# Mask rows written first on GpSimd, the copy of the query rows cut in two, and a schedule planned from other durations

## What was changed

GpSimd writes `ident` and `minus_half`, then the mask rows, and the other constants (`constants()`) only after the first chunk's `a_rstd`. SyncE places the mask rows ahead of the x loads of chunks 2 to 4, which so come after a wait for the rows. The copies are cut differently: key rows of tiles 1 to 3, query rows of tiles 1 to 4, key rows of tiles 4 to 7, and, as a scheduled step `fill` behind tile 3's last load, query rows of tiles 5 to 7. The planner gets other delays for DMAs and loads, doubled durations for TensorE in the first two chunks, other start times and other priorities, and so gives other orders on all engines. The diff (most of the priorities left out):

```diff
@@ -57,7 +57,9 @@
 
 
 HOP, OWN_HOP = 0.13, 0.06
-DMA_LAG = dict(save=2.6, load=2.8, max_rows=2.3, store=2.0)
+DMA_LAG = dict(fill=6.0, save=2.6, load=3.6, max_rows=2.5, store=2.0)
+SAVE_LAG = [2.3, 2.4, 4.2, 4.6, 4.3]
+COLD = 2
 PE_LAG = 0.17
 OVERLAP = dict(DVE=0.06, ACT=0.08, Pool=0.03, PE=0.0, SP=0.0)
 MODE_CHANGE = 0.1
@@ -69,32 +71,32 @@
 FACTOR_STEPS, WEIGHT_STEPS, SPLIT_STEPS = EXP_TERMS + 2, 13, 4
 BIAS_STEPS, MAX_STEPS = 5, 4
 
-WEIGHTS_AT, WT_AT, TANH_AT, VALUES_AT = 4.7, 7.6, 5.1, 4.9
-X_AT = [3.8, 5.9, 8.3, 9.0, 10.2]
-URGENT = [52.1, 57.2, 75.5, 0.8, 29.1]
-URGENT_WEIGHTS = 139.7
-URGENT_LAST = [-18.2, 101.5, 39.5, -36.4, 103.0]
-URGENT_TILES = [34.9, -85.6, 0.0, 62.9, -39.5, 6.1, -59.7, -43.7]
+WEIGHTS_AT, WT_AT, TANH_AT, VALUES_AT = 5.4, 10.0, 5.6, 5.2
+X_AT = [4.2, 6.6, 9.3, 10.0, 11.0]
+URGENT = [259.4, 187.0, 237.2, 59.1, 83.4]
+URGENT_WEIGHTS = 638.6
+URGENT_LAST = [2.6, 29.5, 215.4, -220.1, -116.4]
+URGENT_TILES = [196.0, -21.4, 36.6, 101.0, 64.6, 52.2, -94.4, 14.8]
 ENGINES_AT = dict(DVE=3.3, Pool=3.9, PE=3.6, ACT=3.9, SP=9.0)
 
 FIRST_CHUNKS = [(0, 1), (1, 1), (2, 2), (4, 2), (6, 2)]
 FIRST_ON_ACT, LAST_ON_ACT = (2, 3, 4), (0, 1, 2)
 ATTENTION = [0, 1, 2, 3, 5, 6, 7, 4]
 LAST_CHUNKS = [(0, 2), (2, 2), (5, 1), (6, 2), (4, 1)]
-SOONER = {"a_aggr": 2.2, "a_amax": -23.5, "a_exponent": 103.9, "a_floor": 22.0, "a_inv": -4.5, "a_nmr": -60.0,
...
+SOONER = {"a_aggr": -10.4, "a_amax": -49.0, "a_exponent": -4.2, "a_floor": 41.3, "a_inv": -35.1, "a_nmr": 6.6,
...
 
 
 class Plan:
@@ -139,6 +141,8 @@
     def chain(self, steps, n, size, after, least=0.0):
         held = None
         for name, engine, fixed, each, use in steps:
+            if engine == "PE" and name[0] in "ab" and n < COLD:
+                fixed, each = 2.0 * fixed, 2.0 * each
             after = [self.step(name, n, engine, fixed + each * size, after, use, held if use == FREE else None, least)]
             if use == TAKE:
                 held = after[0]
@@ -242,6 +246,9 @@
             self.chain(steps, c, n, [("o_norm", i) for i in range(i0, i0 + n)])
             for name, *_ in steps:
                 self.nodes[name, c]["urgent"] = URGENT_LAST[c]
+        self.nodes["a_rstd", 0]["time"] += 2.2
+        self.step("fill", 0, "SP", 0.62, [("load", (self.per_batch - 1, PARTS))])
+        self.also("products", (self.attention[self.per_batch], 0), ("fill", 0))
         for name, node in self.nodes:
             if name in ("load", "products", "top", "split", "maxT", "maxT_copy", "max_rows", "scores", "exp", "pv", "o_copy",
                         "back", "o_recip", "o_norm"):
@@ -267,6 +274,8 @@
 
         def lag(node, follower):
             engine = nodes[node]["engine"]
+            if node[0] == "save":
+                return SAVE_LAG[node[1]]
             if engine == "SP":
                 return DMA_LAG[node[0]]
             if engine == "PE":
@@ -448,8 +457,8 @@
         consts_set, deltas_loaded, ffn_w_loaded, weights_loaded, bias_loaded = [
             ctx.enter_context(nc.semaphore(n))
             for n in ("consts_set", "deltas_loaded", "ffn_w_loaded", "weights_loaded", "bias_loaded")]
-        tanh_done, filled, later_set, later_placed = [ctx.enter_context(nc.semaphore(n)) for n in (
-            "tanh_done", "filled", "later_set", "later_placed")]
+        tanh_done, filled, late_filled, later_set, later_placed = [ctx.enter_context(nc.semaphore(n)) for n in (
+            "tanh_done", "filled", "late_filled", "later_set", "later_placed")]
 
         x_loaded, saved = [[ctx.enter_context(nc.semaphore(f"{name}{c}")) for c in range(len(plan.first))]
                            for name in ("x_loaded", "saved")]
@@ -497,19 +506,23 @@
                 sp.dma_start(w_nat[:, n, :], w.rearrange("(h d) i -> d h i", d=DH)).then_inc(weights_loaded, 16)
             for n, w in enumerate((wv_dram, wo_dram)):
                 sp.dma_start(w_nat[:, 2 + n, :], w).then_inc(weights_loaded, 16)
+            sp.wait_ge(later_set, 4 + 2 * ORDERED)
+            for stack, rows in ((k_stack, later_k), (q_stack, later_q)):
+                sp.dma_start(stack[PARTS_ROWS:ALL_ROWS, 0],
+                             rows[PARTS_ROWS:ALL_ROWS, :].unsqueeze(1).to_broadcast([ALL_ROWS - PARTS_ROWS, H, P]))\
+                    .then_inc(later_placed, 16)
             for c, (i0, n) in enumerate(plan.first[2:], 2):
                 sp.dma_start(x_in[:, i0:i0 + n, :], x_tiles[:, i0:i0 + n, :]).then_inc(x_loaded[c], 16)
 
-            sp.wait_ge(later_set, 4 + 2 * ORDERED)
-            for stack, rows in ((k_stack, later_k), (q_stack, later_q)):
-                sp.dma_start(stack[PARTS_ROWS:ALL_ROWS, 0], rows[PARTS_ROWS:ALL_ROWS, :].unsqueeze(1).to_broadcast([ALL_ROWS - PARTS_ROWS, H, P]))\
-                    .then_inc(later_placed, 16)
+            def fill(stack, tiles, source=0):
+                return sp.dma_start(stack[PARTS_ROWS:ALL_ROWS, tiles].rearrange("r i h t -> r i (h t)"),
+                                    stack[PARTS_ROWS:ALL_ROWS, source].rearrange("r h t -> r (h t)").unsqueeze(1)
+                                    .to_broadcast([ALL_ROWS - PARTS_ROWS, tiles.stop - tiles.start, H * P]))
+
             sp.wait_ge(later_placed, 2 * 16)
-            for stack in (k_stack, q_stack):
-                k = stack.shape[1] - 1
-                sp.dma_start(stack[PARTS_ROWS:ALL_ROWS, 1:].rearrange("r i h t -> r i (h t)"),
-                             stack[PARTS_ROWS:ALL_ROWS, 0].rearrange("r h t -> r (h t)").unsqueeze(1)
-                             .to_broadcast([ALL_ROWS - PARTS_ROWS, k, H * P])).then_inc(filled, 16)
+            fill(k_stack, slice(1, NT)).then_inc(filled, 16)
+            fill(q_stack, slice(1, NT + 1)).then_inc(filled, 16)
+            fill(k_stack, slice(NT, TILES)).then_inc(filled, 16)
 
             for step, n in plan.steps_of("SP"):
                 if step == "save":
@@ -529,10 +542,14 @@
                         part_rows = slice((part - 1) * PARTS * DH, part * PARTS * DH)
                         sp.dma_start(k_stack[part_rows, i].rearrange("r h t -> r (h t)"),
                                      scratch[i, 1].rearrange("n (d h) t -> d n (h t)", d=DH)).then_inc(k_loaded[i], 16)
+                elif step == "fill":
+                    fill(q_stack, slice(NT + 1, TILES), NT).then_inc(late_filled, 16)
                 elif step == "max_rows":
                     sp.wait_ge(*after("maxT_copy", n))
                     sp.wait_ge(later_placed, 2 * 16)
-                    sp.wait_ge(filled, 2 * 16)
+                    sp.wait_ge(filled, 3 * 16)
+                    if n >= NT:
+                        sp.wait_ge(late_filled, 16)
                     sp.dma_start(q_stack[PARTS_ROWS:PARTS_ROWS + PARTS, n], max_T[:, n, :]).then_inc(max_rows[n], 16)
                 elif step == "store":
                     tiles, _ = chunk(step, n)
@@ -549,33 +566,36 @@
             G = nc.gpsimd
             G.memset(ident[:], 0.0).then_inc(consts_set, 1)
             G.memset(minus_half[:], -0.5).then_inc(consts_set, 1)
-            G.memset(ident_bf[:], 0.0).then_inc(consts_set, 1)
-            G.memset(bias_rhs[:], 0.0).then_inc(consts_set, 1)
-            G.memset(ones_bf[:], 1.0).then_inc(consts_set, 1)
-            G.memset(neg_ident[:], 0.0).then_inc(consts_set, 1)
-            pool.wait_ge(consts_set, 6)
-            G.affine_select(out=ident[:], in_=ident[:], compare_op=ALU.not_equal, fill=1.0, base=0,
-                            pattern=[[-1, P]], channel_multiplier=1).then_inc(consts_set, 1)
-            G.affine_select(out=ident_bf[:], in_=ident_bf[:], compare_op=ALU.not_equal, fill=1.0, base=0,
-                            pattern=[[-1, P]], channel_multiplier=1).then_inc(consts_set, 1)
-            G.affine_select(out=neg_ident[:], in_=neg_ident[:], compare_op=ALU.not_equal, fill=-1.0, base=0,
-                            pattern=[[-1, P]], channel_multiplier=1).then_inc(consts_set, 1)
-
+
+            def later_rows(rows, compare, fill, base, pattern, by_row):
+                G.affine_select(out=rows[:], in_=rows[:], compare_op=compare, fill=fill, base=base, pattern=[[pattern, P]],
+                                channel_multiplier=by_row).then_inc(later_set, 1)
+
+            G.memset(later_k[:], 0.0).then_inc(later_set, 1)
             G.memset(later_q[:], 0.0).then_inc(later_set, 1)
-            G.memset(later_k[:], 0.0).then_inc(later_set, 1)
+            pool.wait_ge(later_set, 1)
+            later_rows(later_k, ALU.is_gt, -2.0 ** LATER_TOP, -ORDERED * (LATER - 1), -1, ORDERED)
             pool.wait_ge(later_set, 2)
-            G.affine_select(out=later_k[:], in_=later_k[:], compare_op=ALU.is_gt, fill=-2.0 ** LATER_TOP,
-                            base=-ORDERED * (LATER - 1), pattern=[[-1, P]], channel_multiplier=ORDERED).then_inc(later_set, 1)
+            later_rows(later_q, ALU.not_equal, 2.0 ** QUERY_TOP, ORDERED * LATER, 1, -ORDERED)
             pool.wait_ge(later_set, 3)
```

(47 more changed lines are left out.)

## The program it belongs to

```python
def reference(x, Wq, Wk, Wv, Wo, weight, bias, delta_w, delta_act):    # x: (16, 512, 128) float32
    x = x + 0.5 * ffn(layernorm(x), weight, bias, delta_w, delta_act)
    x = x + attn(layernorm(x), Wq, Wk, Wv, Wo)
    x = x + 0.5 * ffn(layernorm(x), weight, bias, delta_w, delta_act)
    return x

def attn(x, Wq, Wk, Wv, Wo):         # 16 heads of 8, causal
    logits = einsum('bhqd,bhkd->bhqk', q, k) * 8 ** -0.5
    logits = where(triu(ones(T, T), k=1), -max_float, logits)
    return softmax(logits) @ v ... @ Wo.T

def ffn(x, weight, bias, delta_w, delta_act):     # both operands rounded to 4-bit floats in blocks of 32
    return einsum('bsd,od->bso', mxfp4(x, delta_act), mxfp4(weight, delta_w)) + bias
```

## Where the time went without the edit

| what | value |
|---|---|
| median of 3 runs | 161.75 us (161.16 to 162.51) |
| profiled execution, its own time | 162.2 us |
| its span, slowest core (core 0) | 160.7 us; the others 153.8 to 160.1 us |
| busy, share of span | PE 69%, PEld 51%, DVE 60%, ACT 48%, POOL 17% |
| chain that ended last | PE 49%, DMA 16%, issue 11%, DVE 10%, ACT 6% |
| GpSimd, constants | 1.06 to 2.8 us |
| GpSimd, mask rows | 2.80 to 7.0 us |
| 0 to 20 us | PE busy 2.38 us, DVE 12.07 us, DMA share 0.65, PEclk 1.00 |
| 28 to 44 us | PE busy 7.21 us, DVE 7.59 us, ACT 5.83 us, DMA share 0.58, PEclk 0.93 |
| 44 to 66 us | PE busy 17.54 us, DMA share 0.61, PEclk 0.81 |
| 66 to 90 us | PE busy 23.73 us, DMA share 0.32, PEclk 0.51 |

### Its profile

One profiled execution on the slowest core, in us unless ns is written; L12 is line 12 of the kernel. 1 busy time (PEld: TensorE's weight loads), 2 busy tenths in 40 slices (PEclk: granted clock), 3 DMA queues, 4 the chain that ended last, 5 costly groups with the idle time before them and its releaser, 6 DMA issues.

```text
span 160.7 us, 4432 instructions; the slowest of 8 cores (153.8 to 160.7 us)
## 1 busy us (share of the span) xinstructions
PE 111.0 (69%) x1387; PEld 81.8 (51%) x1387; DVE 96.7 (60%) x267; ACT 77.5 (48%) x173; POOL 26.6 (17%) x95
## 2 busy tenths in 40 slices
PE   0021268592079975899999989997999788896013
PEld 0010045271067843665568878875867467673002
DVE  0379985963062868565673674789999446034871
ACT  3742218635005561542154578827888659752010
POOL 6672062212001020010002020021033010000400
PEclk9999999999655999655555899999999999999755
DMA  2693998772663478665200000000000010001001
GB/s 40 144 142 67 158 168 139 113 127 71 169 175 95 101 184 192 164 154 143 64 0 4 3 6 2 4 7 3 0 4 4 5 40 6 0 22 32 2 0 49
DMA packets 13710, 11.26 MB, mean 70 GB/s; under 512 B 9048, under 2 KB 11864, under 8 KB 13688
## 3 DMA queue, kind: packets, MB, share of 16 engines
q1 hardware_dynamic: 13400, 10.98, 32.3%
q10 hardware_dynamic: 288, 0.00, 0.1%
HBM read 5.64 MB, written 2.10 MB: 48 GB/s over the span
## 4 chain that ended last, share of the span: by engine, by line
PE 49%; DMA 16%; issue 11%; DVE 10%; ACT 6%; SPq 3%; POOL 2%; ACTq 0%; DVEq 0%; POOLq 0%
PE bank L892 31%; PE top L892 13%; DMA qk_scratch<-qk_parts 9%; DMA q_stack<-max_T 3%; DVE neg_max L869 3%; DMA k_stack<-qk_scratch 3%; PE bank L1033 2%; DMA delta<-L_ffn_delta_w 2%; SPq L530 2%; ACT values L645 2%; ACT probs L694 2%; SPq L525 1%; ACT xqT L627 1%; ACT zT L627 1%; DVE stats L781 1%
## 5 line engine op out<-in xcount | busy, mean ns | idle before, releaser
L869 DVE TENSOR_REDUCE neg_max<-top 128x2 f32<-128x768 f32 (+3 forms) x44 | 48.4, 1123 | 29.3 <-PE top L892 29.0
L694 ACT ACTIVATE probs<-bank 128x512 f32<-128x512 f32 (+1 forms) x88 | 43.8, 560 | 19.8 <-PE bank L892 19.6
L892 PE MATMUL top<-k_stack,q_stack 75*128 75x128 bf16 (+3 forms) x224 | 30.3, 286 | 8.5 <-DMA k_stack<-qk_scratch 6.8
L892 PE MATMUL bank<-q_stack,k_stack 75*128 75x128 bf16 (+1 forms) x320 | 30.0, 235 | 4.4 <-DMA q_stack<-max_T 2.1
L892 PEld LDWEIGHTS bank<-q_stack,k_stack 75*128 75x128 bf16 (+1 forms) x320 | 21.9, 105 | 11.2 <-issue 10.1
L892 PEld LDWEIGHTS top<-k_stack,q_stack 75*128 75x128 bf16 (+1 forms) x224 | 19.1, 115 | 15.3 <-issue 13.9
L892 PE MATMUL bank<-probs,values 128*32 128x128 f32 x640 | 25.7, 296 | 0.7 <-ACT probs L694 0.5
L892 PEld LDWEIGHTS bank<-probs,values 128*32 128x32 f32 x640 | 17.2, 116 | 5.1 <-issue 3.2
L612 POOL CAST max_parts<-neg_max 128x16 bf16<-128x16 f32 x8 | 1.7, 212 | 62.8 <-DVE neg_max L869 62.8
L920 PE MATMUL bank<-ident_bf,xq 128*128 128x128 bf16 x13 | 2.3, 252 | 13.2 <-DVE xq L854 13.2
L627 ACT ACTIVATE o_T<-bank 128x512 f32<-128x512 f32 x8 | 4.8, 597 | 11.5 <-PE bank L892 11.5
(11 more groups left out here) (124 smaller groups left out, 148.5 us busy)
## 6 DMA issues: line engine op xcount, KB each, us to landing
q_stack<-qk_scratch SPq DMA_DIRECT2D x8, 288.0 KB
k_stack<-qk_scratch SPq DMA_DIRECT2D x24, 96.0 KB
k_stack<-k_stack SPq DMA_DIRECT2D x1, 1344.0 KB, 12.9
q_stack<-q_stack SPq DMA_DIRECT2D x1, 1344.0 KB, 22.6
qk_scratch<-qk_parts SPq DMA_DIRECT2D x3, 384.0 KB, 4.6
x_in<-L_attn_x SPq DMA_DIRECT2D x3, 128.0 KB, 3.6
qk_scratch<-qk_parts SPq DMA_DIRECT2D x2, 192.0 KB, 8.3
out<-x_in SPq DMA_DIRECT2D x3, 128.0 KB, 1.8
```

The costliest lines, as they stand in the source:

```text
L694: nc.scalar.activation(probs[:, slot % SLOTS, j * width:(j + 1) * width], bank_of(step, n)[:, 0:width], ACT.Exp, scale=SCALE).then_inc(don ...
L869: V.tensor_reduce(by_head[:, j:j + BANKS_EACH, groups.start:groups.stop], by_bank[:, :, 0:len(groups) * width].rearrange("p b (g k) -> p b ...
L892: return nc.tensor.matmul(out, lhsT, rhs, start=start, stop=True, skip_group_check=True)
```

## Measured

Change in run time: -3.7%.

The kernel takes 155.26 us (median of 4 runs, 153.77 to 156.54) against 161.45 us in the same session (4 runs): a ratio of 0.963, interval 0.956 to 0.970, so 6.2 us or 3.7% faster. In some executions the cores of one die are granted a lower clock and take longer: ratios and intervals here leave such runs out, medians and ranges hold every run, so the two can differ. The profiled execution is the longest of the four (156.54 us, mean span of its cores 152.5 us; in the other three 150.2 to 151.4), so its spans are 1 to 2 us longer than those of the others.

What follows compares the result with a forecast made beforehand. The prediction took DMA to bound the kernel where the change acts, with mask-row copies delaying the first saves. From 161.75 us it took 5.8 for the earlier start and added 1.5 back: about 157.5 us, range 153.0 to 162.5.

Steps and rivals of the forecast that it cites:

- The copies delay the first save: Before attention: mask-row copies of 1344 KB each hold up the saves; with 2112 KB ahead, saves land at 31.5 to 32 us.
- First products 5 to 6 us sooner, near 39 us: Start of attention on TensorE: first products near 39 us in place of 44.36, 5 to 6 us sooner.
- The placing ahead of the x loads: SyncE's queue: placing leaves at about 5.6 us instead of 7.08, so copies start near 11.8 us instead of 13.5.
- the later x loads are mostly hidden behind DVE's weight work: Chunks 2 to 4: x loads and constants come 1 to 1.5 us later, most of it hidden by DVE's weight work.
- The time there lies wholly on the chain that ends last: Stretch up to attention's first products: time saved there was taken to shorten the kernel, 5.8 us before deductions.
- 1.5 us taken back: Deduction from the 5.8 us for later x loads and constants, the late copy at 44 to 66 us, and the half-clock stretch.
- The stretch at a granted clock of 0.51 merely moves: TensorE's stretch of work without a pause at clock 0.51 was to shift in time; part of the 1.5 us deducted.
- The slower way: New order puts late copy and loads ahead of saves or row maxima; more half-clock work, about 164 us; slower chance 0.16.

## Afterwards

### Why the number was right and the reason only in part

The main cause of the 6.2 us (161.45 to 155.26, ratio 0.963) is the new order of the engines' steps, SyncE's DMAs among them, and not the earlier start of attention. With the new order alone, copies whole, mask rows late and the first products as late as before (44.5 and 44.6 us), the kernel took 156.36 us against 160.92, some 4.6 us less; its two shorter runs (154.22 and 155.11 us; the other two 157.61 and 159.59, so no interval) lie some 6 us below, where the changed kernel's do. Over all runs the mean span of its cores was 151.9 us against 156.6, and 151.3 in the changed kernel. With the early start alone, in the old order, the ratio was 0.974 (0.969 to 0.979), some 4.2 us less (2.7 by the medians). Together they gave hardly more than the order alone.

- **The copies delay the first save: right.** The two copies of 1344 KB each ended with the first saves. With 2112 KB ahead of them the first load went out at 31.5 us in place of 37.7 (means of the cores; 31.5 to 32 was forecast). With the copies whole and all else changed it went out at 36.2.
- **First products 5 to 6 us sooner, near 39 us: right.** 38.6 in place of 44.6. The steps on the way were off in parts: the copies start at 12.3 us on average (11.8 forecast), at 11.2 on the best core and 14.1 on the worst, and the first save is issued 0.6 us later, at 28.4, where the prediction left it at 27.9.
- **The placing ahead of the x loads: worth nothing by itself.** With GpSimd's and SyncE's old beginning in the changed kernel, the copies started 1.3 us later, but the first save was ready 1.6 us sooner, and the time was 155.45 us, the same within the measurement. That the later x loads are mostly hidden behind DVE's weight work doesn't hold: on core 1 the chain that ended last runs through one of them, which took 7.14 us to land.
- **"The time there lies wholly on the chain that ends last": this is the step that failed.** The prediction took a start of attention 5 to 6 us sooner as an end that much sooner. The start does lie on that chain, but a later bound takes it over: the small DMA (12 KB) that brings each tile's row maxima, which stands in SyncE's queue among the loads, and TensorE's pauses and half clock behind it. Four kernels have the new order and all of the copies: with whole copies and late mask rows, with whole copies, with late mask rows, and as changed. Their first products start at 44.5, 43.3, 39.9 and 38.6 us, and the row maxima of tile 3 are issued at 79.1, 79.0, 79.4 and 79.3 us. In the new order a start 5.9 us sooner is worth nothing 35 us on.
- **1.5 us taken back: mis-sized.** What is taken back is all of the start's advantage in the new order, and the prediction gave the new order nothing, where it brings 6.9 us at tile 3's maxima (86.0 to 79.1). The 4.3 us that it counted for the start (5.8 less 1.5) aren't there, and the 4.6 to 6 us of the order were left out; that two errors of different sign brought 157.5 us near the measured 155.26 is luck.
- **"The stretch at a granted clock of 0.51 merely moves": wrong.** It can go altogether. With the new order alone the clock is 1.00 on all eight cores from 56 to 92 us. Between tile 1's and tile 3's maxima the low clock costs an estimated 5.6 us before, 4.0 in the changed kernel and nothing in the new order alone (mean of the cores: length of the stretch times what the clock lacks to 1.00).
- **The slower way** (late copy and loads ahead of row maxima, TensorE working at half clock) was the right mechanism with the wrong weight. The late copy stands behind tile 1's maxima and ahead of the loads of the next tiles; tile 2's maxima are ready at 64.1 us and leave at 66.8; on core 2 TensorE waits 3.3 us for them and then has a clock of 0.69 from 72 to 80 us. With only 36 KB copied there (mask left out for tiles 5 to 7) tile 3's maxima came at 74.7 us in place of 79.3 in the profiled execution, with 0.9 us of pauses and an estimated 0.9 us of low clock from tile 1's maxima on, in place of 2.9 and 4.0. So there the 576 KB do give much of the early start back. But that execution has the lowest mean span of four: over all of them it was 150.1 us against 151.3, and the time was 155.73 us (152.66 to 156.70), so a gain in time isn't shown. Nor did moving the 576 KB behind tile 2's maxima help tile 3's (78.8 us): TensorE then paused for the copy itself.

What the new order does differently is shown by its own trace and by one narrow run. Before, TensorE ran dry for 1.9 us on tile 1's row maxima and then worked at a clock of 0.60 from 64 to 72 us (core 2; on core 0 at 0.51 from 66 to 90; on cores 3 and 6 the half clock came only behind tile 2's). Pauses and low clock together make up what separates the kernels between tile 1's and tile 3's maxima: 26.1 us before, of which 2.2 pause and an estimated 5.6 low clock, and 19.3 in the new order, with 0.1 and nothing (7.7 us of difference by the estimate, which is somewhat too high, for the 6.8 measured). The changed kernel has 2.9 and 4.0 of them again, and 24.5 us. Issuing tile 1's maxima two loads sooner in the kernel before took that pause and the half clock away and had tile 2's maxima ready 3.6 us sooner (68.3, 71.9), but they then stood behind loads in SyncE's queue until 72.5, TensorE paused 4.7 us on core 2 and fell to half clock, and the kernel took 163.18 us, 1.1% more. In the new order alone tile 2's maxima are ready at 68.5 and leave at 69.0. So it takes both: no pause at tile 1, and SyncE's turn free when tile 2's maxima come. How much of the gain is SyncE's order and how much that of the other engines wasn't separated; no run took SyncE's new order alone.

The Trainium skill, "TensorE: Matmul & The Clock Gate", section "HAM oscillation — how this bites in real kernels", tells of a wait for a DMA that sends the array back to its lower clock, so that the work behind it starts cold. The trace agrees in most cases (a pause of 1.9 us and 0.60 behind it, one of 3.3 and 0.69, one of 4.7 and 0.70 then 0.66). It isn't the whole of it: with the 36 KB copy, one core's clock fell to 0.50 from 72 to 88 us behind a wait of 0.7 us, and on core 6 of the changed kernel it was 0.50 from 52 to 72 us behind waits of 1.9 and 0.9 us. Nor does every pause bring it: on core 3 of the kernel before a wait of 1.3 us for tile 1's maxima left it at 1.00 up to 76 us.

### What to carry to other kernels

A gain at the head of a pipeline is worth what the next bound leaves of it: follow milestones (here each tile's row maxima, when they are ready and when their DMA leaves) through the trace before adding the head's microseconds to the sum. A queue that is served in order is a resource of its own: a small DMA that the critical engine waits for (12 KB) should not stand behind bulk loads, and here moving one of them didn't help, as the next one found its turn taken. A difference between two traces has to stand in the other runs as well: here two profiled executions differ by 4.4 us in mean span, all runs of the two kernels by 1.2. When a schedule is planned anew, treat that as a change with a size of its own, and time it alone.

### What the runs showed of the hardware

- A pause of TensorE can cost more than itself: 1.9 us of waiting before were followed by 8 us at a mean clock of 0.60, and the mean clock over the span hardly tells kernels apart (0.864 to 0.908 before, 0.881 to 0.915 in the new order alone). Where the low stretch falls matters: in the new order alone it lies ahead of 52 us on every core (up to 92 us), in part while TensorE waits for loads anyway (7.7 to 10.3 us on six cores).
- SyncE's three issues of the x loads took 1.45 us in total before and 3.75 us behind the two placings of 192 KB (core 1, from 7.09 us on), and the three issues of key rows behind the late copy took 3.72 us, against 2.15 behind the copy of 36 KB and 2.12 for the next three (core 2). In both pairs the issues behind the larger transfers last longer.
- Another engine's queue didn't bring the 12 KB of maxima in sooner: issued by ScalarE they took 3.9 to 5.0 us to land for tile 1 and 5.1 to 6.7 for tile 2, issued by SyncE in the kernel before 4.1 to 4.9 us for either (cores on whose chain they stand).
